# Layer 1's attention taken block of tokens by block, with the next block's queries and the output projection made beside it

**Profile.** One profiled execution on the slowest core, in us unless ns is written; L12 is line 12 of the kernel. 1 busy time (PEld: TensorE's weight loads), 2 busy tenths in 40 slices (PEclk: granted clock), 3 DMA queues, 4 the chain that ended last, 5 costly groups with the idle time before them and its releaser, 6 DMA issues.

```text
span 5241.4 us, 78892 instructions; the slowest of 8 cores (5223.2 to 5241.4 us)
## 1 busy us (share of the span) xinstructions
PE 4310.0 (82%) x28068; PEld 1439.1 (27%) x28068; DVE 1665.6 (32%) x2192; ACT 3972.0 (76%) x3302; POOL 230.3 (4%) x282
## 2 busy tenths in 40 slices
PE   6777777878697999969977668888888888888888
PEld 3311111111132333334443222222222222222223
DVE  5631212121346333387733331121111111111113
ACT  4689999999623999652222239999999999999990
POOL 0120000000000000030011110000000000000001
PEclk9866555555598999999989889999999999999999
DMA  4130000000113000174340010000000000000007
GB/s 118 33 49 1 1 1 1 1 1 1 53 55 93 16 17 32 53 238 108 110 138 29 29 28 5 6 5 5 5 5 6 5 5 5 6 5 5 5 4 257
DMA packets 95296, 202.08 MB, mean 39 GB/s; under 512 B 12489, under 2 KB 49354, under 8 KB 93902
## 3 DMA queue, kind: packets, MB, share of 16 engines
q1 hardware_dynamic: 69870, 139.88, 8.3%
q0 software_dynamic: 25056, 57.16, 4.5%
HBM read 149.55 MB, written 71.04 MB: 42 GB/s over the span
## 4 chain that ended last, share of the span: by engine, by line
ACT 42%; PE 31%; issue 17%; DVE 6%; DMA 2%; POOL 1%; ACTq 1%; DVEq 0%; POOLq 0%; SPq 0%
ACT l_PT L1504 27%; ACT l0a_PT L534 14%; PE l0f_PS L935 4%; PE l0f_PAV L949 4%; PE l_PLH L1261 3%; PE f_PP L775 2%; PE fin_PO L1544 2%; PE g_PK L1602 2%; PE g_PV L1629 2%; PE g_PR L1615 2%; PE l0f_PSM L963 1%; PE l0a_PS L470 1%; PE l0a_PAV L489 1%; ACT l0q_sq L183 1%; PE l_PLH L1243 1%
## 5 line engine op out<-in xcount | busy, mean ns | idle before, releaser
L1504 ACT ACTIVATE l_PT<-l_PS,bound 128x2048 bf16<-128x2048 f32 x1365 | 1970.8, 1538 | 25.2 <-PE l_PS L1445 21.5
L534 ACT ACTIVATE l0a_PT<-l0a_PS,bound 128x1024 bf16<-128x1024 f32 (+4 forms) x768 | 1049.1, 1441 | 51.8 <-PE l0a_PS L470 42.3
L1445 PE MATMUL l_PS<-l_qw,l_kT 64*128 64x512 bf16 x4096 | 682.8, 381 | 270.2 <-ACT l_PT L1504 266.0
L1459 PE MATMUL l_PAV<-l_PT,l_V 128*64 128x512 bf16 x4096 | 707.2, 396 | 20.3 <-DVE l_pavc L1515 19.5
L1472 PE MATMUL l_PSM<-l_PT,l_ones 128*64 128x512 bf16 x4096 | 674.6, 380 | 8.1 <-DVE l_sums L1517 8.1
L470 PE MATMUL l0a_PS<-l0a_qT,l0a_kT 32*128 32x512 bf16 (+3 forms) x2304 | 412.7, 529 | 215.0 <-ACT l0a_PT L534 210.1
L1515 DVE COPY l_pavc<-l_PAV 128x512 f32<-128x512 f32 x64 | 44.3, 692 | 1645.5 <-PE l_PAV L1459 1645.5
L997 ACT ACTIVATE l0f_PT<-l0f_PS,bound 128x1536 bf16<-128x1536 f32 (+1 forms) x330 | 475.5, 1501 | 56.5 <-PE l0f_PS L935 55.0
L1445 PEld LDWEIGHTS l_PS<-l_qw,l_kT 64*128 64x128 bf16 x4096 | 164.3, 93 | 851.4 <-issue 851.2
L489 PE MATMUL l0a_PAV<-l0a_PT,l0a_V 128*32 128x512 bf16 (+3 forms) x2304 | 315.2, 538 | 20.0 <-DVE l0a_PT L557 18.3
L557 DVE TENSOR_TENSOR l0a_PT<-l0a_PT,l0a_tri 128x256 bf16<-128x256 bf16 x256 | 65.9, 289 | 818.4 <-ACT l0a_PT L534 814.8
(11 more groups left out here) (228 smaller groups left out, 4119.5 us busy)
## 6 DMA issues: line engine op xcount, KB each, us to landing
l0q_x<-x SPq DMA_DIRECT2D x32, 512.0 KB, 3.8
tail_x<-x SPq DMA_DIRECT2D x32, 512.0 KB, 5.3
x<-tail_x SPq DMA_DIRECT2D x32, 512.0 KB, 3.6
g_x<-x SPq DMA_DIRECT2D x32, 512.0 KB, 5.5
a<-g_x POOLq DMA_DIRECT2D x32, 512.0 KB, 4.0
fin_x<-a SPq DMA_DIRECT2D x32, 512.0 KB, 5.7
out<-fin_x POOLq DMA_DIRECT2D x32, 512.0 KB, 5.6
kT0f<-f_slk SPq DMA_DIRECT2D x64, 128.0 KB, 1.8
```

Source lines behind the costliest of these rows:

```text
L534: a.activation(cols(B.PT[k % 6], cnt, lead), cols(B.PS[k % 2], cnt, lead), AF.Exp, bias=K.a0.cb[:], scale=1.0).then_inc(B.s_exp, 1)
L1445: ins = pe.matmul(B.PS[k % 2][:, o:o + 512], A.kT[v][64 * ii:64 * ii + 64, 128 * kt:128 * kt + 128], B.qw[n % 2][64 * ii:64 * ii + 64, :], ...
L1459: ins = pe.matmul(B.PAV[64 * ii:64 * ii + 64, :], A.V[:, 256 * kt + 64 * gr:256 * kt + 64 * gr + 64], pt[:, o:o + 512], start=(kt == 0), s ...
L1504: a.activation(B.PT[k % 6][:, 0:1024 * cnt], B.PS[k % 2][:, 0:1024 * cnt], AF.Exp, bias=K.a1.cb[:], scale=0.125).then_inc(B.s_exp, 1)
```

**Old kernel.**

| | before |
|---|---|
| median of 3 runs | 5244.4 us (5242.63 to 5247.14) |
| profiled execution: time | 5242.88 us |
| profiled execution: span | 5241.4 us, slowest core of 5223.2 to 5241.4 us |
| PE busy | 4310.0 us (82%) |
| ACT busy | 3972.0 us (76%) |
| DVE busy | 1665.6 us (32%) |
| exponentials of layer 1 (L1504) | 1365 of them, 1970.8 us busy, 25.2 us idle before them |

**Task.**

```python
def _L1_attn_ref(x, w_q, w_k, w_v, w_o):
    ...
    q = (x @ w_q).reshape(B, S, N_HEAD, HEAD_DIM).transpose(0, 2, 1, 3)
    k = (x @ w_k).reshape(B, S, N_KV_HEAD, HEAD_DIM).transpose(0, 2, 1, 3)
    v = (x @ w_v).reshape(B, S, N_KV_HEAD, HEAD_DIM).transpose(0, 2, 1, 3)
    q = _apply_rope(q)
    k = _apply_rope(k)
    ...
    scores = jnp.einsum('bhqd,bhkd->bhqk', q, k) * scale
    attn = jax.nn.softmax(scores, axis=-1)
    out = jnp.einsum('bhqk,bhkd->bhqd', attn, v)
    out = out.transpose(0, 2, 1, 3).reshape(B, S, D_MODEL)
    return out @ w_o
...
x = x + _L1_attn_ref(xn, ...) + _L1_ffn_ref(xn, ...)
return x
```

**Patch.** The `_r` stage makes all keys and values, but the queries of the first block alone. The attention then goes through 32 blocks (512 tokens by four heads, two windows) in the order of the tokens. Scores are grouped by units of 512 columns, three banks and two in turn, 52 groups to a block; the freed bank `PF` takes one small job at a time, at the groups that `R_FIRST` names: the two halves of the next block's queries, their arrangement, their norm, the block's own bound (a logarithm and an exponential on ScalarE at group 37), and from the fifth block on the two halves of the output projection of 128 tokens. The two long kinds are spread over two groups each. The sums are taken four units at a time, each into 32 rows of PSUM, and a matmul with `E2` adds up the four and spreads them. `_fin` keeps the last four token tiles. The order of two jobs of VectorE in `_r` (`longest`, `rotate`) is turned round, and the loads of the tables there wait for the weights.

```diff
@@ -1188,7 +1188,8 @@
 def r_blocks():
-    return [("q", jp, w) for jp in range(4) for w in range(NW)] + [("k", 0, w) for w in range(NW)]
+    return [("q", 0, 0)] + [("k", 0, w) for w in range(NW)]
...
@@ -1198,6 +1199,8 @@
 def sp_r(sp, K):
     B = K.r
+    for i in range(3):
+        sp.wait_ge(B.s_w[i], 16 * NC)
...
-    for n in range(4 * NW):
-        kind, jp, w = R_BLOCKS[n]
-        sp.wait_ge(B.s_ev, n + 1)
-        sp.dma_start(out=K.qT1f[256 * jp:256 * jp + 256, 512 * w:512 * w + 512].rearrange(
-            "(v p) c -> p v c", v=2), in_=B.q64[n % 2][:].rearrange("p (v c) -> p v c", v=2)
-        ).then_inc(B.s_st[n % 2], 16)
-    for b in range(2):
-        sp.wait_ge(B.s_st[b], 16 * 16)
...
-                a.wait_ge(B.s_st[n % 2], 16 * (n // 2))
-            a.activation(B.q64[n % 2][:], B.PX[:], AF.Copy, bias=0.0, scale=1.0).then_inc(
-                B.s_ev, 1)
+            a.activation(A.qw[0][:], B.PX[:], AF.Copy, bias=0.0, scale=1.0).then_inc(B.s_ev, 1)
         else:
...
@@ -1375,13 +1367,13 @@
         v.reduce_max(B.norm[:, n:n + 1], B.PN[:], axis=AX.X).then_inc(B.s_nr, 1)
     for s in range(R_STEPS):
+        if 0 <= s - 4 < R_NB:
+            longest(s - 4)
         if s < R_NB:
             rotate(s)
-        if 0 <= s - 4 < R_NB:
-            longest(s - 4)
...
+R_ABLOCKS = 4 * NW
+R_GROUPS = [(5 * (i // 2) + 3 * (i % 2), 3 - i % 2) for i in range(50)] + [(125, 2), (127, 1)]
+R_NG = len(R_GROUPS)
+R_NPT = 8
+R_FIRST = {"lo": 8, "hi": 10, "place0": 13, "place1": 15, "norm": 18, "turn": 32, "out0": 35,
+           "out1": 39, "bound": 44}
+R_LONG = ("lo", "hi", "out0", "out1")
...
+def r_quads(G):
+    b, g = divmod(G, R_NG)
+    u0, cnt = R_GROUPS[g]
+    return 32 * b + (u0 + cnt - 1) // 4 + 1
...
+def pool_ra(g, K):
...
+    for t in range(NT - 4):
+        g.wait_ge(B.s_ff, r_made(t + 4, "out1"))
+        g.dma_start(out=K.out_dram[128 * t:128 * t + 128, :],
+                    in_=B.xs[t % 2][:]).then_inc(B.s_st[t % 2], 16)
...
 def pe_ra(pe, K):
     B = K.ra
     A = K.a1
...
+    def scores(G):
+        b, g = divmod(G, R_NG)
+        u0, cnt = R_GROUPS[g]
+        if G >= 2:
+            pe.wait_ge(B.s_exp, G - 1)
         for i in range(cnt):
...
+            v, kt = divmod((u0 + i) // 2, NT)
+            ii = (u0 + i) % 2
+            if b and kt == 0 and ii == 0:
+                pe.wait_ge(B.s_ff, r_made(b - 1, f"place{v}"))
+            ins = pe.matmul(B.PS[G % 2][:, 512 * i:512 * i + 512],
+                            A.kT[v][64 * ii:64 * ii + 64, 128 * kt:128 * kt + 128],
+                            A.qw[b % 2][64 * ii:64 * ii + 64, 512 * v:512 * v + 512],
+                            start=True, stop=True, tile_position=(64 * ii, 0))
         ins.then_inc(B.s_s, 1)
...
+    def values(G):
+        b, g = divmod(G, R_NG)
+        u0, cnt = R_GROUPS[g]
+        for i in range(cnt):
+            v, kt = divmod((u0 + i) // 2, NT)
+            ii = (u0 + i) % 2
+            n = 2 * b + v
+            if kt == 0 and ii == 0 and n:
+                pe.wait_ge(B.s_pav, n)
             gr = 2 * v + ii
...
+            if kt == NT - 1 and ii == 1:
+                ins.then_inc(B.s_av, 1)
+    def sums(b, quad):
+        v, q = divmod(quad, 16)
+        n = 2 * b + v
+        if q == 0 and n:
             pe.wait_ge(B.s_psm, n)
...
+        for r in range(4):
+            u = 4 * quad + r
+            g = [x[0] for x in R_GROUPS if x[0] <= u].index(max(
+                x[0] for x in R_GROUPS if x[0] <= u))
+            i = u - R_GROUPS[g][0]
+            ins = pe.matmul(B.PSM[32 * r:32 * r + 32, :], B.ones32[:],
+                            B.PT[(R_NG * b + g) % R_NPT][:, 512 * i:512 * i + 512],
+                            start=(q == 0), stop=(q == 15), tile_position=(0, 32 * r),
                             skip_group_check=True)
         ins.then_inc(B.s_sm, 1)
+    def total(n):
+        pe.wait_ge(B.s_part, n + 1)
+        pe.matmul(B.PSM[:], B.E[:], B.part[:], start=True, stop=True).then_inc(B.s_tot, 1)
+    def beside(b, what, part):
+        i = R_SLOTS[b, what]
+        if i and part == 0:
+            pe.wait_ge(B.s_ff, i)
+        jp, w = (b + 1) % 4, (b + 1) // 4
+        if what in ("lo", "hi"):
+            col = 128 * jp + 512 * (what == "hi")
+            for ci in range(4 * part, 4 * part + 4):
+                ins = pe.matmul(B.PF[:], A.wq[:, 1024 * ci + col:1024 * ci + col + 128],
+                                K.xnT1(ci, 1 + 512 * w, 512), start=(ci == 0),
+                                stop=(ci == NC - 1))
+        elif what in ("place0", "place1"):
+            v = int(what == "place1")
+            pe.wait_ge(B.s_rot, b + 1)
+            pe.matmul(B.PF[:], A.P1m[v][:], B.rot[:, 0:512], start=True, stop=False)
+            ins = pe.matmul(B.PF[:], A.P2m[v][:], B.rot[:, 512:1024], start=False, stop=True)
+        elif what == "norm":
+            pe.wait_ge(B.s_sq, b + 1)
+            pe.matmul(B.PF[:], A.block[:], B.sq[:, 0:512], start=True, stop=False)
+            ins = pe.matmul(B.PF[:], A.block[:], B.sq[:, 512:1024], start=False, stop=True)
+        elif what == "turn":
+            ins = pe.matmul(B.PF[0:1, 0:128], B.norm[:], K.consts["identf"][:], start=True,
+                            stop=True)
+        elif what == "bound":
+            pe.wait_ge(B.s_vn, b + 1)
+            ins = pe.matmul(B.PF[:, 0:1], K.consts["onesrow_f"][:], B.mb[:, 4:5], start=True,
+                            stop=True)
+        else:
+            h = int(what == "out1")
+            t = b - 4
+            ao = K.ao1[t // 4 % 2]
+            if part == 0:
+                pe.wait_ge(K.fin.s_w, 16 * NC)
+                pe.wait_ge(B.s_ao, 8 * (t // 4 + 1))
+            for c in range(4 * part, 4 * part + 4):
+                ins = pe.matmul(B.PF[:], ao[c][:, 128 * (t % 4):128 * (t % 4) + 128],
+                                K.fin.wo[:, 1024 * c + 512 * h:1024 * c + 512 * h + 512],
+                                start=(c == 0), stop=(c == NC - 1))
+        if part or what not in R_LONG:
+            ins.then_inc(B.s_fp, 1)
     pe.wait_ge(B.s_c, 1)
+    pe.wait_ge(B.s_e, 16)
     scores(0)
     scores(1)
...
+    for G in range(R_ABLOCKS * R_NG):
+        b, g = divmod(G, R_NG)
+        if G + 2 < R_ABLOCKS * R_NG:
+            scores(G + 2)
+        pe.wait_ge(B.s_exp, G + 1)
+        values(G)
+        u0, cnt = R_GROUPS[g]
+        for u in range(u0, u0 + cnt):
+            if u % 64 == 7 and 2 * b + u // 64:
+                total(2 * b + u // 64 - 1)
+            if u % 64 == 15:
+                for quad in range(u // 4 - 3, u // 4 + 1):
+                    sums(b, quad)
+            elif u % 4 == 3 and u % 64 > 15:
+                sums(b, u // 4)
+        for what, at in R_FIRST.items():
+            if at == g and (b, what) in R_SLOTS:
+                beside(b, what, 0)
+            if at + 1 == g and what in R_LONG and (b, what) in R_SLOTS:
+                beside(b, what, 1)
+    total(2 * R_ABLOCKS - 1)
 def act_ra(a, K):
     B = K.ra
...
+    for b in range(R_ABLOCKS):
+        if b:
+            a.wait_ge(B.s_ff, r_made(b - 1, "bound"))
+        for g, (u0, cnt) in enumerate(R_GROUPS):
+            G = R_NG * b + g
+            a.wait_ge(B.s_s, G + 1)
+            if G >= R_NPT:
+                a.wait_ge(B.s_sm, r_quads(G - R_NPT))
+            a.activation(B.PT[G % R_NPT][:, 0:512 * cnt], B.PS[G % 2][:, 0:512 * cnt], AF.Exp,
+                         bias=K.a1.cb[b % 2][:], scale=0.125).then_inc(B.s_exp, 1)
+            if g == 37 and b < R_ABLOCKS - 1:
+                a.wait_ge(B.s_m, b + 1)
+                a.activation(B.mb[:, 2:3], B.mb[:, 1:2], AF.Ln, bias=0.0, scale=1.0).then_inc(
+                    *K.act.up())
+                a.wait_ge(*K.act.now())
+                a.activation(B.mb[:, 3:4], B.mb[:, 2:3], AF.Exp, bias=0.0, scale=0.5).then_inc(
+                    B.s_v, 1)
 def dve_ra(v, K):
     B = K.ra
+    A = K.a1
     c = K.dve
...
+    v.memset(B.ones32[:], 1.0).then_inc(B.s_c, 1)
+    def end(n):
+        b, vv = divmod(n, 2)
+        w, jp = divmod(b, 4)
+        if n:
+            v.wait_ge(B.s_ao, n)
         v.wait_ge(B.s_av, n + 1)
         v.tensor_copy(B.pavc[:], B.PAV[:]).then_inc(B.s_pav, 1)
...
+        v.wait_ge(B.s_sm, 16 * (n + 1))
+        v.tensor_copy(B.part[:], B.PSM[:]).then_inc(B.s_part, 1)
+        v.wait_ge(B.s_tot, n + 1)
+        v.tensor_copy(B.tot[:], B.PSM[:]).then_inc(B.s_psm, 1)
         v.wait_ge(B.s_psm, n + 1)
...
+        v.reciprocal(B.rec[:], B.tot[:]).then_inc(*c.up())
         v.wait_ge(*c.now())
...
+        if w >= 2:
+            v.wait_ge(B.s_fp, r_made(4 * w - 1, "out1"))
+        v.tensor_tensor(K.ao1[w % 2][2 * jp + vv][:], B.pavc[:], B.rec[:],
+                        OP.mult).then_inc(B.s_ao, 1)
+    def beside(b, what):
+        jp, w = (b + 1) % 4, (b + 1) // 4
+        cos, sin = B.tab[w % 2][:, 0:512], B.tab[w % 2][:, 512:1024]
+        v.wait_ge(B.s_fp, r_made(b, what))
```

(155 more changed lines are left out.)

124 lines of the change are left out of this document (40 added, 84 removed).

**Forecast.** The prediction took ScalarE's exponentials to set the attention's pace. From 5244 us it took 352 us of removed query and projection work and added 160 us of attention, about 5050 us; it predicted 5045 us, range 4965 to 5115 us.

**Effect.** New time over old: 0.9965, so close to no change.

The kernel takes 0.9965 of the time before, with a 95% interval of 0.9954 to 0.9977: some 18 us less than 5244 us, about 5226 us. (In some executions one die runs at a lower granted clock and the time is some per cent longer; all times compared here are from the others.) The profiled execution took 5239.6 us, its span is 5238.0 us on core 5. The forecast was 5045 us, so the time lies far outside its range, on the slow side, though the sign was right.

A forecast was written before the change was run, and what follows sets the result against it.

The forecast's parts named there:

- the sign: Whole kernel: faster than the 5244 us before, given 0.94; within 0.2% 0.02, slower 0.04.
- this work fits beside ScalarE's exponentials: Attention: a new block's 60 us of TensorE fit on average within 62.6 us of ScalarE, though not where put.
- the attention grows: Attention: with the moved work it takes about 2150 us against 1991 us, 160 us more.
- The saving: Stages before and behind the attention: 254 us of queries and 98 us of projection go, together 352 us.
- The projection: Stage behind the attention: matmuls start over 113 us, 28 of 32 tiles go, saving 98 us.
- ScalarE's own pace: Attention: exponentials take 62.6 us a block, 2003 us for 32; with window ends and logarithms 2050 us.
- TensorE's work: Attention: 235 or so passes a block at an estimated 0.25 us take 60 us.
- Running dry: Attention: four half query jobs in a row and the arrangement's VectorE wait idle ScalarE some 3 us per block, 100 us.
- The other outcome that I had named: Attention: TensorE bounds throughout at 75 us a block, 2400 us, kernel near 5300 us; slower as a whole had 0.04.

**Why the prediction was wrong.**

**The main cause.** The change takes queries and output projection out of two stages in which ScalarE was mostly idle (busy 58 of the 262 us of query matmuls, and not at all in the projection) and puts them into the attention, where it turns TensorE into the bound. The step of the forecast that failed is that this work fits beside ScalarE's exponentials: I gave a block (512 tokens by four heads) 60 us of TensorE against 62.6 us of ScalarE, let ScalarE run dry for 3 us of it, and came to 67 us. Measured, TensorE has 68.2 us of work in a block, ScalarE runs dry for 9.7 us, and the block takes 74.6 us. On core 0 the stages before and behind lose 417 us (319 and 98 us), and the attention grows by 385 us, from 1987 to 2372 us, where I forecast 160. With all that work beside left out, the attention in the new grouping took 2113 us and the kernel 4962 us; so 259 us of the 385 are the work beside, for which I had 100, and 126 us the regrouping itself (scores in three and two PSUM banks instead of four and two, sums in 32 rows), for which I had some 60.

**The saving was taken too small.** I counted 254 us for 31 query blocks and 98 us for the projection, 352 us. The projection was right; the attention began 319 us earlier instead of 254 us. I shared out the 262 us of the query matmuls evenly, 8.2 us a block, without asking why a block took so long, and missed the exchange of two VectorE jobs. In the old order VectorE rotated a block and only then took the norm of the block four back, TensorE needed that norm's PSUM before it could project the next block, and so from the fifth block on a ring arose: 7.9 us a block, and 9.6 us in the blocks in which the granted clock fell to 0.50 (39 steps in 331 us on core 0). That order changed alone in the kernel before brought it down to 4.7 us a block at a granted clock of 1.00 and gave about 155 us (5087 and 5092 us against about 5244 us), far more than the whole change; against that kernel the change loses some 136 us. In the changed kernel nine blocks are left there, whose eight steps take 34.4 us, and the first eight steps of the old order took 51.2 us. So of the 319 us some 280 are the 31 blocks (331 less 51), 17 the new order, and the other 22 lie at the two ends of the stage. 17 us are about what the change won: without the new order it would, by this sum, have gained next to nothing. That sum was not run.

**ScalarE's own pace was about right.** I put it at 2050 us with ends of windows and logarithms, 64 us a block. Measured, a block without work beside takes 63.2 us of ScalarE (66.0 less 2.8 idle), and 64.9 us with it. (The slope of 0.842 us for 1024 columns, from which I worked out the exponential of 1536, should read 0.862, the difference of 1.967 and 1.105 us; the 1.54 us that I took from it are right, and measured.)

**TensorE's work was taken too small.** I estimated 60 us a block from some 235 passes, a pass being matmuls that run side by side, at a flat 0.25 us, although the trace before showed 0.27 us. It is 68.2 us of busy time; 58.5 us of it are there without any work beside. In the trace of the changed kernel a matmul follows one of its own form after 0.21 to 0.24 us, but one of another form mostly after 0.31 to 0.33 us (scores on half the rows, values on half the columns, sums on a quarter of them, queries on the whole array). The Trainium skill, page "TensorEngine Tiling (Array Packing)", section "Key Properties", says that changing the tiling mode drains the engine; the trace fits it, at about 0.10 us a change. Before, the sums followed the values in one form, after 0.225 us in the mean; in 32 rows they follow after 0.32 us. Counted from the program, a new block has some 145 changes, about 14 us, where I had carried over a mean price from a mix with fewer. Each window (a pair of heads by 512 queries, two to a block) takes another 1.1 us for the adding up of its sums in f32. The price agrees with a run from the other side: with the sums taken eight units at a time, 12 changes fewer a block, TensorE's busy time fell from 68.2 to 66.9 us.

**Running dry was taken too small, for a reason that I had only half.** I forecast that ScalarE waits for 3 us a block, from four half jobs in a row (a half is four matmuls of the queries or the projection) and the wait for the rotation. It is 9.7 us, 2.8 of them even without work beside, where one window passes into the next (in the kernel before 0.8 for the same work); there TensorE adds up in f32 and takes sixteen sums at once, each some 1 us long like half a job. Bunching is the smaller part: the same work put apart won back only 1.7 us. What holds everywhere, by the program, is that scores lead by two groups (a group is what one exponential takes), since each waits for the exponentials whose PSUM it overwrites. Half a job of 0.97 us costs ScalarE 0.5 to 0.6 us in most places even when it stands alone, and time in which TensorE is ahead can't be saved up: it still waits for ScalarE 3.8 us a block. Kernels with pieces of other lengths speak against the rule that TensorE's total work decides. Sums taken eight units at a time gave TensorE 1.2 us less work a block and made the block 0.8 us longer. The same jobs, put apart and cut into one, two and four pieces, gave it 67.7, 67.9 and 68.6 us of work, and blocks of 73.5, 72.9 and 72.0 us (the last also began at other groups). That the lead of two groups is the reason is inferred: no run changed it.

**Together.** TensorE's 68.2 us of work and its 6.4 us of gaps (3.8 for ScalarE, 1.3 for the rotated queries, 1.0 for the values' PSUM to be copied, small ones) make the block's 74.6 us. I had 67. Over 32 blocks, of which the first four lack the projection's work and the last the queries', that makes the 222 us by which the attention exceeds my 2150 us; the larger saving hid 65 us of them. So the sign, on which I had put 0.94, came out right by luck, through a saving that I had not seen. The other outcome that I had named, TensorE the bound at 75 us a block and 2400 us of attention, is what happened (74.6 and 2372 us); its 5300 us were too high since they held the same small saving. TensorE's busy time in the attention is 2161 us on core 0, so even without a gap it could hardly have come below my 2150 us. What it could come to with few gaps is open: the best placing that was run, each long job in four pieces, took 5152 to 5164 us. A longer lead of the scores was not tried, as all eight PSUM banks are in use.

**What to carry to other kernels.**

An engine's idle share is no store that work can be poured into: where the other engine is fed through two buffers, ask of each piece how long it holds the engine, and whether that fits between two deadlines. Price matmuls by the changes between forms as well as by passes, reading start to start in the trace, since a packing that halves the passes may add a change at each. And before moving a slow stage's work elsewhere, read what makes the stage slow: here two swapped jobs of VectorE were worth some 155 us, the move 18.

**What was not expected of the hardware.**

The price of a change of matmul form, and the half clock in the ring, above. And a stretch of the profiled execution after, on core 5: windows of 100 us with busy time and instructions of each engine, granted clock, DMA share and GB/s.

```profile
3800.00:3900.00 100.00, 89.73 (x567) 24.81 (x565) 27.80 (x36) 86.21 (x72) 0.53 (x1) 1.00 0.05 17
3900.00:4000.00 100.00, 95.41 (x549) 24.78 (x548) 26.80 (x33) 82.21 (x69) 0.53 (x1) 0.88 0.03 11
4000.00:4100.00 100.00, 95.03 (x528) 23.95 (x528) 23.12 (x30) 81.62 (x68) 1.06 (x2) 0.82 0.06 22
4100.00:4200.00 100.00, 90.95 (x573) 25.36 (x573) 31.76 (x38) 84.35 (x70) 0.53 (x1) 1.00 0.05 17
...
3935.00:4090.00 155.00, 148.25 (x809) 36.93 (x808) 40.67 (x50) 122.26 (x101) 1.06 (x2) 0.81 0.04 14
```

TensorE is 89 to 93% busy in all other windows of 100 us of this attention, at a granted clock of 1.00. Here, under work of the same kind, it fell to 0.81 for some 160 us, neither the 1.00 nor the 0.50 that the trace shows elsewhere in the attention; it came back to 1.00 under the same work. TensorE was busy 95% of the stretch and ScalarE 79%, where it is busy 84 to 91% otherwise. The attention took 2388 us on this core and 2389 us on core 4, which had the same stretch, and 2372 to 2375 us on the others. In the trace of the kernel before, no such stretch is on record. What set it off, no run here shows.
